# A windowed-attention and ternary-FFN kernel: the opening reordered, V as a buffer for weight pieces, one value half a slot later

### What is the reference?

```python
x = x + layernorm(attention(layernorm(x)))      # x: (8, 1024, 512) float32
x = x + layernorm(ffn(layernorm(x)))
# attention: 16 heads of 32, q/k/v = x @ W.T + b, sliding window of 256 keys, softmax, @ Wo.T + bo
# ffn, on x:  bitlinear(x, w) = x @ (ternary(w) * scale(w)).T,  scale = mean |w| of a row,
#             ternary(w) = clip(round(w / scale), -1, 1)
h = bitlinear(x, w_fc) + gate * (x @ v.T @ fast_b.T @ u.T)    # w_fc: (2048, 512), rank 16
r = max(h, 0)
return bitlinear(r * r, w_proj)                                # w_proj: (512, 2048)
```

### What does the change do?

- The opening's work is placed by finer tables. Only the first quarter (one 128-column chunk of four) of Wq's and Wk's parts is made ahead of the first products; the other three quarters follow. All four products of head group 0 and 1 come before Wv's maximum is turned and before the x of step 1 is turned.
- POOL's 16 casts of key rows become four ACT instructions at the very start of ACT's queue; POOL's memset of the same tile moves ahead of the first `a_rstd`.
- SP no longer loads bo, u, v, fast_b, gate and Wo ahead of the loop, but in opening slot 38, behind the third staging transfer (`late_loads`). bv has its own semaphore.
- ACT loads only pieces 0 and 1 ahead of the loop, pieces 2 to 4 in opening slots 64 to 66. Piece 4 has a buffer of its own in V chunks 4 to 7; the junk output goes to x2T.
- `thresholds` has one internal wait fewer; pieces 4 to 7 get their absolute sum from one ACT instruction of 2048 columns instead of four of 512, and DVE's small reduction of the four is gone.
- Wo's maximum moves from opening slot 62 to 74, its scale to 79, its parts to 82 and 85. Query/key products of step 1 come one slot later.
- In every step, the values' half (0, 0) is issued in slot 36 instead of 35, and the piece (1, 1) of the second FFN matmul in slot 67 instead of 68, which is one slot earlier.

```diff
-V_SLOT = {35: (0, 0), 37: (0, 1), 43: (1, 0), 45: (1, 1)}
+V_SLOT = {36: (0, 0), 37: (0, 1), 43: (1, 0), 45: (1, 1)}
-FF2_SLOT = {59: (0, 0), 60: (0, 1), 62: (0, 2), 64: (0, 3), 66: (1, 0), 68: (1, 1), 70: (1, 2), 74: (1, 3)}
+FF2_SLOT = {59: (0, 0), 60: (0, 1), 62: (0, 2), 64: (0, 3), 66: (1, 0), 67: (1, 1), 70: (1, 2), 74: (1, 3)}
...
-PIECE_SLOT = {58: 0, 64: 1, 69: 2, 76: 3, 81: 4, 88: 5, 94: 6, 100: 7}
+PIECE_SLOT = {60: 0, 64: 1, 71: 2, 75: 3, 81: 4, 86: 5, 91: 6, 100: 7}
...
-        f_raw = [PTw[:, 0:4 * D], PTw[:, 4 * D:8 * D], r2_raw[0], r2_raw[1], r2_raw[0], r2_raw[1], r2_raw[0], r2_raw[1]]
-        f_junk = V[:, 6:8].rearrange("p c d -> p (c d)").bitcast(F16)
+        v_raw = V[:, 4:8].rearrange("p c d -> p (c d)")
+        f_raw = [PTw[:, 0:4 * D], PTw[:, 4 * D:8 * D], r2_raw[0], r2_raw[1], v_raw, r2_raw[0], r2_raw[1], r2_raw[0]]
+        f_junk = x2T[:].rearrange("p a k n -> p (a k n)")
...
+            def late_loads():
+
                 sp.dma_start(W["bo"][:], ...).then_inc(M["small1"], 16)
...
-                load_weight(3)
-                load_natural(2)
+                sp.dma_start(w_raw[3], A["Wo"]).then_inc(M["w_in3"], 16)
...
                 act.preload_act_table_set(EXP_LN_SET)
-                weight_hi(0)
+                act.wait_ge(M["key_rows"], 2)
+                for r in range(GROUP):
+                    act.activation(QK3[ST:P, r:HEADS:GROUP, 1:, :].rearrange("p h b n -> p h (b n)"),
+                                   W["ksel"][ST:P, r:r + 1]....to_broadcast([P - ST, NGROUP, RING]),
+                                   ACT.Copy).then_inc(M["key_placed"], 1)
+                weight_hi(0, 0, 1)
                 for i in range(TILES):
                     a_hi(0, i)
-                weight_hi(1)
-                for n in range(4):
+                weight_hi(1, 0, 1)
+                weight_hi(0, 1, KD)
+                weight_hi(1, 1, KD)
+                for n in range(2):
                     load_piece(n)
...
-                weight_lo(0)
-                weight_lo(1)
+                weight_lo(0, 0, 1)
+                weight_lo(1, 0, 1)
                 query_key_consts()
-                v.tensor_scalar(idn, idf, -1.0, None, ALU.mult).then_inc(M["neg_ready"], 1)
+                weight_lo(0, 1, KD)
...
-                if n >= 4:
-                    then(v.tensor_reduce(s2[:, c0:c0 + 1], s2p[:, 4 * c0:4 * c0 + 4], AX.X, ALU.add))
-                then(v.tensor_scalar(s[:, c0:c0 + w], s[:, c0:c0 + w], w / (4.0 * D), EPS, ALU.mult, ALU.max))
-                v.tensor_scalar(h[:, 0, c0:c0 + w], s[:, c0:c0 + w], -0.5, None, ALU.mult)
-                then(v.tensor_scalar(h[:, 1, c0:c0 + w], s[:, c0:c0 + w], 0.5, None, ALU.mult))
+                v.tensor_scalar(h[:, 0, c0:c0 + w], s[:, c0:c0 + w], -0.5 * mean, -0.5 * EPS, ALU.mult, ALU.min)
+                v.tensor_scalar(h[:, 1, c0:c0 + w], s[:, c0:c0 + w], 0.5 * mean, 0.5 * EPS, ALU.mult, ALU.max)
+                then(v.tensor_scalar(s[:, c0:c0 + w], s[:, c0:c0 + w], mean, EPS, ALU.mult, ALU.max))
...
+                g.memset(QK3[ST:P, :, 0, :], 0.0).then_inc(M["key_rows"], 1)
+                g.wait_ge(M["key_rows"], 3)
                 a_rstd(0)
...
-                for h in range(HEADS):
-                    r = h % GROUP
-                    last = g.tensor_copy(QK3[ST:P, h, 1:, :].rearrange("p b n -> p (b n)"),
-                                         W["ksel"][ST:P, r:r + 1].to_broadcast([P - ST, RING]))
```

More of the change, by code:

```diff
@@ L480, in body @@
                         stack(0, 0, hg)
+                    for _ in prologue(it, LATE_LOADS, s, 0):
+                        late_loads()
                     for t, p, (hg, w) in due(it, QK_SLOT, s, 4, 2, QK_EARLY, 3):
@@ L613, in weighted_values @@
                 need(pe, M["OT_lo"], t * NGROUP + hg)
+                if t == 0 and hg == 0:
+                    pe.wait_ge(M["max_read"], 4)
                 pe.wait_ge(M["V_free"], (t + 1) * TILES)
@@ L652, in queries_keys @@
             def queries_keys(t, hg, w):
-                if t == 0 and hg == 0:
-                    pe.wait_ge(M["w_lo"], w + 1)
+                if t == 0 and hg < 2:
+                    pe.wait_ge(M["w_lo"], 2 * hg + w + 1)
                 if w == 0:
@@ L771, in body @@
                         queries_keys(t, hg, w)
+                    for k in prologue(it, VALUE_TURN, s, 0):
+                        turn_columns(k, [red[:, 4:5]])
+                    for t in prologue(it, SECOND_TURN, s, 0):
+                        for i in range(TILES):
+                            turn_x(t, i)
                     for t, p, (i, half) in due(it, WO_SLOT, s, 0, -1):
@@ L835, in piece_sums @@
             def piece_sums(n, q):
+                if n > 3 and q > 0:
+                    return
                 act.wait_ge(M[f"f_in{n}"], 16)
                 need(act, M["f_sums"], n)
-                s, c0 = (s1, 4 * n) if n < 4 else (s2p, 4 * (n - 4))
+                if n > 3:
+                    act.activation(f_junk, f_raw[n], ACT.Abs, accum_out=s2[:, n - 4:n - 3]).then_inc(M["f_sums"], 1)
+                    return
                 ins = act.activation(f_junk[:, q * D:(q + 1) * D], f_raw[n][:, q * D:(q + 1) * D], ACT.Abs,
-                                     accum_out=s[:, c0 + q:c0 + q + 1])
+                                     accum_out=s1[:, 4 * n + q:4 * n + q + 1])
                 if q == 3:
@@ L949, in body @@
                             a_hi(t, i)
-                    for t in prologue(it, {SECOND_X: 1}, s, 5):
-                        for i in range(TILES):
-                            a_hi(t, i)
-                    for w in prologue(it, {VALUE_SCALE: 2}, s, 4):
+                    for w in prologue(it, VALUE_HI, s, 0):
                         weight_hi(w)
@@ L963, in body @@
                                 take_factors(h)
-                    for w in prologue(it, {WO_SCALE: 3}, s, 9):
+                    for w in prologue(it, WO_HI, s, 0):
                         weight_hi(w)
@@ L973, in body @@
                             qk_bias(t, hg)
+                    for t in prologue(it, SECOND_HI, s, 0):
+                        for i in range(TILES):
+                            a_hi(t, i)
                     ok, t, p, i = lagged(it, s, LAG_OT_HI)
@@ L1446, in weights @@
                 g.tensor_copy(idb, idf).then_inc(M["pool_ready"], 1)
+                for part in range(2):
+                    last = g.affine_select(out=W["ksel"][:], in_=W["ksel"][:], compare_op=ALU.not_equal, fill=KAPPA,
+                                           base=-ST - part * GROUP, pattern=[[-1, GROUP]], channel_multiplier=1)
+                    last.then_inc(M["key_rows"], 1)
+                    g.wait_ge(M["key_rows"], part + 1)
+                g.memset(QK3[ST:P, :, 0, :], 0.0).then_inc(M["key_rows"], 1)
+                g.wait_ge(M["key_rows"], 3)
                 a_rstd(0)
@@ L1459, in weights @@
                 last.then_inc(M["pool_ready"], 1)
-                for part in range(2):
-                    last = g.affine_select(out=W["ksel"][:], in_=W["ksel"][:], compare_op=ALU.not_equal, fill=KAPPA,
-                                           base=-ST - part * GROUP, pattern=[[-1, GROUP]], channel_multiplier=1)
-                    last.then_inc(M["key_rows"], 1)
-                    g.wait_ge(M["key_rows"], part + 1)
-                g.memset(QK3[ST:P, :, 0, :], 0.0)
-                for h in range(HEADS):
-                    r = h % GROUP
-                    last = g.tensor_copy(QK3[ST:P, h, 1:, :].rearrange("p b n -> p (b n)"),
-                                         W["ksel"][ST:P, r:r + 1].to_broadcast([P - ST, RING]))
-                last.then_inc(M["key_rows"], 1)
-                g.wait_ge(M["key_rows"], 3)
-                a_rstd(1)
                 g.wait_ge(M["qk_consts"], 1)
@@ L1578, in body @@
                             qk_lo(t, hg)
+                    for t in prologue(it, SECOND_STATS, s, 1):
+                        a_rstd(t)
                     for t, p, i in due(it, Y_NORM, s, 1, -1):
```

89 lines of the change are left out of this document (49 added, 40 removed).

### What did one profiled run look like?

One profiled execution on the slowest core, in us unless ns is written; L12 is line 12 of the kernel. 1 busy time (PEld: TensorE's weight loads), 2 busy tenths in 40 slices (PEclk: granted clock), 3 DMA queues, 4 the chain that ended last, 5 costly groups with the idle time before them and its releaser, 6 DMA issues.

```text
span 2284.1 us, 61076 instructions
## 1 busy us (share of the span) xinstructions
PE 2191.4 (96%) x20149; PEld 1655.8 (72%) x20149; DVE 1738.3 (76%) x4619; ACT 1637.0 (72%) x4647; POOL 1474.8 (65%) x2570
## 2 busy tenths in 40 slices
PE   4788999999999999999999999999999999999997
PEld 3556777777777777777777777777777777777664
DVE  7887777877778877777787777888778787786764
ACT  3787776777767776777767776677767777677752
POOL 4455666776666776666667666667766667675553
PEclk9899999999999999999999999999999999999999
DMA  6333233223333323333332232332233233322211
GB/s 222 122 94 96 82 94 102 79 90 102 91 96 96 90 76 103 102 88 95 92 94 88 88 101 87 104 92 83 86 101 108 79 97 92 88 82 75 60 39 37
DMA packets 230587, 210.80 MB, mean 92 GB/s; under 512 B 34928, under 2 KB 170096, under 8 KB 229248
## 3 DMA queue, kind: packets, MB, share of 16 engines
q1 hardware_dynamic: 227584, 198.51, 29.1%
q10 hardware_dynamic: 2688, 8.39, 1.0%
HBM read 137.53 MB, written 67.17 MB: 90 GB/s over the span
## 4 chain that ended last, share of the span: by engine, by line
PE 87%; DVE 5%; ACT 4%; issue 2%; DMA 1%; POOL 1%; SPq 0%; ACTq 0%; POOLq 0%; DVEq 0%
PE Ab L634 21%; PE F L704 19%; PE F L731 16%; PE Cb L634 9%; PE Ob L624 7%; PE Tb L606 6%; PE S L590 6%; PE F L716 3%; ACT Sm L852 1%; DVE Sm L1172 1%; ACT x2T L906 1%; ACT qk L899 0%; ACT qk L897 0%; ACT PT L870 0%; DVE r L1298 0%
## 5 line engine op out<-in xcount | busy, mean ns | idle before, releaser
L870 ACT ACTIVATE PT<-Tb 128x384 f32<-128x384 f32 x896 | 440.4, 491 | 442.5 <-PE Tb L606 438.6
L1172 DVE CUSTOM_DVE_ANT_0 Sm<-S,mask,scales 128x384 f32<-128x384 f32 (+2 forms) x1024 | 572.2, 561 | 219.6 <-PE S L590 212.5
L852 ACT ACTIVATE Sm<-Sm,nmax 128x384 f32<-128x384 f32 (+2 forms) x1024 | 584.5, 571 | 108.1 <-DVE nmax L1172 106.0
L704 PE MATMUL F<-x2T,t 128*128 128x256 f16 x4096 | 489.1, 272 | 0.0
L731 PE MATMUL F<-t,r 128*128 128x512 f16 x2048 | 482.0, 379 | 1.3 <-DVE r L1298 1.2
L704 PEld LDWEIGHTS F<-x2T,t 128*128 128x128 f16 x4096 | 397.9, 98 | 52.2
L634 PE MATMUL Ab<-xT,w_attn 128*128 128x256 f16 x2928 | 366.2, 276 | 4.3 <-DVE w_attn L1026 4.3
L731 PEld LDWEIGHTS F<-t,r 128*128 128x128 f16 x2048 | 197.4, 97 | 197.4 <-DVE r L1298 1.7
L590 PE MATMUL S<-QK 96*128 96x384 f16 (+2 forms) x1280 | 316.7, 280 | 8.7 <-DVE nmax L1172 5.9
L1410 POOL TENSOR_TENSOR lnrs<-lnve,nhalf 128x1 f32<-128x1 f32 x192 | 122.6, 638 | 310.7 <-DVE lnve L1260 127.3
L634 PEld LDWEIGHTS Ab<-xT,w_attn 128*128 128x128 f16 x2928 | 282.2, 99 | 55.3 <-issue 12.6
(11 more groups left out here) (199 smaller groups left out, 3285.1 us busy)
## 6 DMA issues: line engine op xcount, KB each, us to landing
QK<-qk_hop SPq DMA_DIRECT2D x768, 64.0 KB, 2.0
qk_hop<-qkp SPq DMA_DIRECT2D x128, 256.0 KB, 2.1
x<-in_x SPq DMA_DIRECT2D x64, 256.0 KB, 2.9
x_hop<-sq SPq DMA_DIRECT2D x256, 64.0 KB, 1.8
r<-x_hop SPq DMA_DIRECT2D x64, 256.0 KB, 2.7
out<-yb SPq DMA_DIRECT2D x64, 256.0 KB, 2.2
xa<-in_x SPq DMA_DIRECT2D x30, 512.0 KB, 3.8
xa<-in_xt SPq DMA_DIRECT2D x30, 512.0 KB, 4.4
```

Of the source, the lines that this page charges most:

```text
L704: pe.matmul(Fb[b][:, half * STEP:(half + 1) * STEP], W["t1"][:, mc, k, :], x2T[:, part, k, :], start=(half == 0 and k == 0 and part == 0), ...
L852: act.activation(blk, blk, ACT.Exp, bias=nmax[:, hg % 2, j % 8:j % 8 + 1], scale=-1.0, accum_out=sums[:, hg % 2, j % 8:j % 8 + 1]).then_in ...
L870: act.activation(PT[:, tile % NPT].rearrange("p b n -> p (b n)"), Tb[:, 0:WIN], ACT.Exp, bias=1.0, scale=c_score).then_inc(M["T_exp"], 1)
L1172: v.tensor_tensor_reduce(Sm[:, j % NSM, c0:WIN], Sb[j % 2][:, c0:WIN], W["mask"][:, c0:WIN], W["c"][:, 3:4], 3e38, ALU.add, ALU.min, nmax[ ...
```

### How fast was the old version?

| | us |
|---|---|
| median of three timed runs | 2284.57 (2282.37 to 2287.46) |
| the profiled execution, its own time | 2285.86 |
| its span (first to last instruction) | 2284.1 |
| PE busy | 2191.4 (96%) |
| DVE busy | 1738.3 (76%) |
| ACT busy | 1637.0 (72%) |
| POOL busy | 1474.8 (65%) |

### What was expected?

PE, 96% busy, bounds the steady part; in the opening no engine is full and the order of waits and short DVE work counts. Opening 11.5 plus steps 5.4 make 16.9, from 2285.86 to 2269.0, or 2267.7 in the median; range 2260 to 2278.

### Did it help?

The edit saved 0.86% of the run time.

The changed kernel takes 2266.19 us in the median of 4 runs (2265.05 to 2268.56), the kernel before 2286.02 in 4 runs beside it: a ratio of 0.9914, with a 95% interval of 0.9899 to 0.9929. That is 19.8 us less, where the prediction had 16.9. The profiled spans differ by the same 19.8 us, 2284.1 to 2264.3.

A forecast was written before the change was run, and what follows sets the result against it.

The forecast's parts named there:

- Steps: Every step: values half a slot later removes PE's 28 waits on ACT's query/key copy; 5.4 us, bounds 0 to 5.6.
- Opening, first part: Opening up to the first ternary: L1213 without POOL's casts, quartered low parts; 4 us taken, 2.5 to 5.6.
- The memset's new place and ACT's fills: Early opening: POOL's earlier memset costs nothing; casts moved to ACT hide in its idle time, 0 to 2 us lost, 0 taken.
- The stall at 83.80: Opening: DVE's 5.13 us standstill for a staging transfer nearly goes as statistics are asked for earlier; 4 us, 0 to 5.1.
- the sign named for being wrong: Opening: a DVE wait of over 3 us before Wo's maximum or at a staging copy would show the prediction wrong.
- Late loads: Opening: Wo, small inputs and pieces 2 to 4 arrive in time though loaded later; cost 0, 3 us without that cover.
- Small savings: Opening: eight thresholds lose one internal wait each and four small reductions go; 1.5 us, 0 to 1.7.
- Clock: Opening, 80 to 120 us: part of the PE time lost to a lowered granted clock returns; 2 us, 0 to 5.5.
- The first (the steps' part does not come): Every step: the 0.2 us waits turn up at another copy, only the opening gains; 2273.1 us, chance 0.10.
- The third (POOL is not what held L1213): Opening: L1213 stays at 4.03, new memset or ACT's fills run longer than taken; 2272.7 us, chance 0.06.
- The second (stall back, owed work in full): Opening: DVE's copy waits as before and its owed work shows in full; steps still gain; 2275.2 us, chance 0.15.
- The slower one: Every step: the new slot pair makes PE wait, at 0.8 us gross a step giving 2296.3 us; chance 0.04.

The follow-up runs named there:

- the steps' part alone: Kernel before with only the values half (0, 0) at slot 36 instead of 35 and FFN piece (1, 1) at 67 instead of 68: 2276.31 us, ratio 0.9956.
- group 3 at 77: Changed kernel with the stacking of group 3 in SP's queue at slot 77 instead of 73, behind the first turned shift: 2264.59 us, ratio 0.9902.

### Why was the prediction right, and where it was not?

The mechanism of the steps' part and of the opening's first part was right, that of the stall was not. That the forecast of 2267.7 is only 1.5 us from the measured 2266.19 is partly luck. The change was forecast at 16.9 us and measured at 19.8; two wrong sizes lie on opposite sides, the steps too small by 4.6 and the opening too large by 1.9 (by a mark that varies by up to 2.8), and the kernel before came out 1.5 higher beside the result (2286.02) than in its first runs (2284.57).

- **Steps, 5.4 taken, 10.0 measured.** The mechanism was right, the size wrong: the term multiplied the listed wait of 0.19. The starts in the earlier trace rows had 0.52 between them, 0.35 more than the pipelined distance. The bound "5.6 at best" was no bound.
- **Opening, first part, 4 taken of 2.5 to 5.6.** L1213 at 1 us, the first product near 16.5 (16.01) and the first ternary near 38.8 (37.70) came as worked out. The fills alone are worth 4.6 (3.4 either way), against the 3.0 of L1213; the early first product was worth 0.3 by the medians or 2.3 by the ratio, against 2.0. The first turned shift came at 54.06, not near 58, and the lead was partly lost after it, not before.
- **The memset's new place and ACT's fills, 0 taken, 0 found.** DVE's small L1206 was held from 0.17 to 0.49 us, as feared, and ended at 6.79, ahead of the 9.05 where it is wanted. The fills took 7.29 us (8 taken) and end at 10.52, just ahead of ACT's first work at 10.85.
- **The stall at 83.80, 4 taken of 0 to 5.1.** This step failed: "so the stall nearly goes". It counted 0.9 + 5.1 from the shift to the landed statistics, as if SP were free at the shift. SP stood with the group 3 transfers, which waited for a staging transfer of 7 us. DVE's stall is 3.18 instead of 5.13, and the sign named for being wrong, over 3 us at a staging copy, is there.
- **Late loads, 0 taken.** "SP stands for about 3 us" was 8.6, of which the load of v took 5.92; the trace of the kernel before had it at 9.82, and the estimate passed over that row. The 4 MB were judged by when they are wanted themselves, not by what waits behind them or beside them. Loading Wo and the small inputs early again gives 2.5 us by the medians, within the interval. The 3 us named for a cover that is gone was about the right size.
- **Small savings, 1.5 taken:** nothing measurable.
- **Clock, 2 taken:** in 80 to 120 us the granted clock is 0.74 and 0.83, which costs 0.26 x 13.24 + 0.17 x 13.86 = 5.8 us against the 5.5 of before. Nothing returned.
- **The rivals.** The first (the steps' part does not come) fell by the steps' part alone, 10.0 us. The third (POOL is not what held L1213) fell by the fills on POOL, which bring 4.07 back. The second (stall back, owed work in full) had half of the mechanism but too small a steps' term. The slower one was unlikely here but its price was real: with only the values' slot changed PE waits 0.74 us in each step, with only the FFN piece's slot about as long in 21 of them, and the gain of the whole change is gone.

### What carries over to other kernels?

Price a wait of a pipelined TensorE by the distance between starts, against the same pair where nothing waits, not by the idle time listed beside it: with short matmuls half of the loss is hidden in a modelled end. In a loop that is paced slot by slot a piece moved alone leaves a hole and a crowd; look at what both slots hold afterwards. A load that is early enough for its own reader can still be in the wrong place: ask what stands behind it in the issuing queue, and which short hops share the DMA engines in those microseconds. And before one or two us are read from a single trace, look at two traces of the same code: here they lay up to 2.8 us apart at the end of the opening.

### What was not expected of the hardware?

- One DMA of 32 KB (v, behind u's 128 KB) held SP's queue for 5.92 us at 41.90, for 9.82 at 6.08 in the kernel before, and for 10.19 at 5.70 in the kernel that loads it early, where its neighbours take 0.4 to 0.6.
- A hop of 2 KB to DRAM took 6.3 us to land while the DMA engines were 0.81 busy (54 to 60 us with group 3 at 77); the median of the 30 such hops in that run is 4.2, while a staging of 256 KB has a median of 2.2.
- A DVE instruction on four columns took 1.26 us instead of 0.17 beside one POOL multiplication.
- The same code got a different granted clock between 100 and 130 us in two kernels in which it came 2.6 us apart (0.50 against 0.84 for the product at 110.55 and at 113.16), and the later one won back more than half of its delay by it. Whether its lateness was the reason is not shown.
